# Making the sparse q, k and v of the later batches inside the main loop of a decoder layer

## What was changed

Before the loop only the four tiles of batch 0 are made. Each batch but the last makes the four tiles of the next one in its own second to fourth tile: piece i of tile j stands in slot 8 + 4j + i of the batch. The projection weights, the magnitudes and the selection get buffers of their own; q_t, k_t and v_s hold two batches and alternate. The projection is made in two parts through one bank of PSUM (psN), which the experts' hidden sums (up_ps) give up; these move into psC, and the cross-attention's scores, which use psC, get a wait for the last Gelu of the tile before. The last batch is written out behind a loop that now runs twice.

```diff
-        q_t = sb("q_t", [P, NC, B * T])
-        k_t = sb("k_t", [P, NC, B * T])
-        v_s = sb("v_s", [P, TILES, NH, VW])
+        q_t = sb("q_t", [P, NC, 2 * T])
+        k_t = sb("k_t", [P, NC, 2 * T])
+        v_s = sb("v_s", [P, 2 * QT, NH, VW])
+
+        w_qkv = sb("w_qkv", [P, NC, 3 * D])
...
-        up_ps = [psPU[:, 512 + j * D:512 + (j + 1) * D] for j in range(2)]
+        up_ps = [psC[:, 512 + j * D:512 + (j + 1) * D] for j in range(2)]
+        psN = psPU[:, 512:1024]
...
+                if now is not None and (isinstance(now[0], Linear) or now[0] < B - 1):
+                    g = SLOTS * now[1] + p - START
+                    for j in range(QT):
+                        pieces += upcoming(g - 4 * j, now[0], j)
                 in_order([*pieces, *first(p)])
...
-            with eng.Fori(1, B) as b:
+            with eng.Fori(1, B - 1) as b:
...
+            for qt in range(QT):
+                tile((B - 1, qt), *((B - 1, qt - j) if qt >= j else (B - 2, QT + qt - j) for j in (1, 2)))
...  GpSimd
-            with pool.Fori(1, TILES // 2) as i:
-                i = Linear(i)
-                selected(2 * i, 0)
-                selected(2 * i + 1, 1)
+            for t in range(2, QT):
+                selected(t, t % 2)
...
+                return {6: [(5.3, lambda: choose_next(u)), (23, lambda: keep_queries(u, k))],
+                        7: [(23, lambda: keep_values(u, b, j, k))]}.get(i, [])
...  ScalarE
+            def magnitudes(u, part, k):
+                lo, hi = ((0, 2 * D), (2 * D, 3 * D))[part]
+                act.wait_ge(n_proj, val(2 * u + (part + 1)))
+                if part == 0:
+                    wait(act, n_sel, SPREAD * (u - 1))
+                    wait(act, n_turn, u - 1)
+                nc.scalar.activation(raw_n[k][:, lo:hi], psN[:, 0:hi - lo], ACT.Copy).then_inc(n_raw, 1)
+                wait(act, n_dve, SPARSE * (u - 1) + 7)
+                nc.scalar.activation(mag_n[:, lo:hi], psN[:, 0:hi - lo], ACT.Abs).then_inc(n_raw, 1)
...
+                return {1: [(1.35, lambda: magnitudes(u, 0, k))], 2: [(1.35, lambda: magnitudes(u, 1, k))],
+                        8: [(1.4, lambda: kept_next(u, b, j))]}.get(i, [])
...  TensorE
+                return {0: [(5.7, lambda: project_next(u, b, j, 0))], 1: [(5.7, lambda: project_next(u, b, j, 1))],
+                        7: [(5.7, lambda: turn_next(u, j))]}.get(i, [])
...
             def scores2(c, b):
                 pe.wait_ge(g2_qt, val(NC * c + 2))
+                wait(pe, f_gelu, 2 * NE * c)
...  VectorE
-            with dve.Fori(1, TILES // 2) as i:
-                i = Linear(i)
-                sparsify(2 * i, 0)
-                sparsify(2 * i + 1, 1)
+            for t in range(2, QT):
+                sparsify(t, t % 2)
+
+            def sparse_next(u, lo, hi):
...
+                steps = (group_max, is_max, numbered, lambda: first(0), away, group_max, is_max, numbered, lambda: first(1))
+                for m in range(lo, hi):
+                    wait(dve, n_dve, base + m)
+                    if m == 0:
+                        dve.wait_ge(n_raw, val(4 * u + 4))
+                    if m in (3, 8):
+                        wait(dve, n_sel, SPREAD * u)
+                    steps[m]()
+
+            def upcoming(i, b, j):
+                u = QT * b + j
+                return {2: [(5.6, lambda: sparse_next(u, 0, 1)), (5.7, lambda: sparse_next(u, 1, 2))],
+                        3: [(5.6, lambda: sparse_next(u, 2, 3)), (5.7, lambda: sparse_next(u, 3, 4))],
+                        4: [(4.7, lambda: sparse_next(u, 4, 5)), (5.6, lambda: sparse_next(u, 5, 6)),
+                            (5.7, lambda: sparse_next(u, 6, 7))],
+                        5: [(5.6, lambda: sparse_next(u, 7, 8)), (5.7, lambda: sparse_next(u, 8, 9))]}.get(i, [])
```

More of the change, by code:

```diff
@@ L42 @@
 SEGMENTS = 13
+START = 8
+STEPS = 4 * QT + 5
 class Linear:
@@ L59, with half_of @@
     __radd__, __rmul__ = __add__, __mul__
+def half_of(b):
+    return Linear((b.reg + b.plus % 2) & 1) if isinstance(b, Linear) else b % 2
 def val(n):
@@ L111, in build @@
         half = sb("half", [P, 1])
-        q_t = sb("q_t", [P, NC, B * T])
-        k_t = sb("k_t", [P, NC, B * T])
-        v_s = sb("v_s", [P, TILES, NH, VW])
+        q_t = sb("q_t", [P, NC, 2 * T])
+        k_t = sb("k_t", [P, NC, 2 * T])
+        v_s = sb("v_s", [P, 2 * QT, NH, VW])
+        w_qkv = sb("w_qkv", [P, NC, 3 * D])
+        x_n = [sb(f"x_n{k}", [P, NC, P]) for k in range(2)]
+        raw_n = [sb(f"raw_n{k}", [P, 3 * D]) for k in range(2)]
+        mag_n = sb("mag_n", [P, 3 * D])
+        grp_n = sb("grp_n", [P, 3 * NH])
+        hit_n, nth_n, top1_n, top2_n = (sb(n, [P, 3 * D], BF16) for n in ("hit_n", "nth_n", "top1_n", "top2_n"))
+        same_n = sb("same_n", [P, 3 * D], BF16)
         k2_bd = sb("k2_bd", [P, B, NC, 8, CTX])
@@ L209, in build @@
         rstd_z = sb("rstd_z", [FIRST, 1])
-        w_qkv = S_all[:, :, :].rearrange("p k n -> p (k n)")[:, 0:NC * 3 * D].rearrange("p (c n) -> p c n", c=NC)
         flat_S = S_all[:, :, :].rearrange("p k n -> p (k n)")
@@ L218, in build @@
         halves = [flat_S[:, (NC + 1) * 3 * D:][:, j * 3 * D // 2:(j + 1) * 3 * D // 2] for j in range(4)]
-        hit, nth, sel, same_head = (t.bitcast(BF16)[:, 0:3 * D] for t in halves)
+        hit, nth, sel = (t.bitcast(BF16)[:, 0:3 * D] for t in halves[:3])
+        same_head = same_n
         top1, top2 = (t.bitcast(BF16)[:, 0:3 * D] for t in y)
@@ L234, in build @@
         gates_z = psC[:, 0:TWICE * FIRST].rearrange("p (e n) -> p e n", e=TWICE)
-        up_z = psC[:, 512:512 + TWICE * NC * FIRST].rearrange("p (e c n) -> p e c n", e=TWICE, c=NC)
+        up_z = psC[:, 256:256 + TWICE * NC * FIRST].rearrange("p (e c n) -> p e c n", e=TWICE, c=NC)
         values_ps = [(psB if b < 2 else psPU[:, 512:1024])[:, b % 2 * D:(b % 2 + 1) * D] for b in range(B)]
         sum_z = psS[0:NE, 0:2]
-        up_ps = [psPU[:, 512 + j * D:512 + (j + 1) * D] for j in range(2)]
+        up_ps = [psC[:, 512 + j * D:512 + (j + 1) * D] for j in range(2)]
+        psN = psPU[:, 512:1024]
         turn = psB[:, 0:D].rearrange("p (c n) -> p c n", c=NC)
@@ L302, in build @@
         out_done = sem("out_done")
+        ld_xn = [sem(f"ld_xn{k}") for k in range(2)]
+        n_proj, n_raw, n_dve, n_sel, n_turn, n_kept = (sem(n) for n in (
+            "n_proj", "n_raw", "n_dve", "n_sel", "n_turn", "n_kept"))
         gate_rows = nc.dram_tensor("gate_rows", (NE, P), F32).ap()
@@ L331, in in_order, with timeline @@
                 piece()
-        def timeline(eng, attention, segment, last, again, first=lambda p: []):
+        def timeline(eng, attention, segment, last, again, upcoming, first=lambda p: []):
             def slot(p, now, prev, before):
@@ L387, in _ @@
             sp.dma_start(ones[:, :], a["ones"]).then_inc(ld_const, 16)
-            with sp.Fori(0, TILES // 2 - 1) as i:
-                i = Linear(i)
-                for k in range(2):
-                    sp.wait_ge(a_proj, val(2 * i + (k + 1)))
-                    load_xt(2 * i + (k + 2), k)
+            for t in range(2, QT):
+                sp.wait_ge(a_proj, t - 1)
+                load_xt(t, t % 2)
             x_tiles = a["x"].rearrange("(t p) n -> p t n", p=P)
@@ L410, in spread_gates, with load_next, tile_io @@
                 sp.dma_start(gate_b[:, :, :], gate_rows.partition_broadcast(P)).then_inc(f_bc, 16)
-            for c in range(QT):
-                load_rows(c, c % 2)
-                if c >= 2:
+            def load_next(b, j):
+                u = QT * b + j
+                wait(sp, n_proj, 2 * (u - 1))
+                sp.dma_start(x_n[j % 2][:, :, :], a["x_t"].rearrange("(c p) n -> p c n", p=P)[:, :, ds((u + QT) * P, P)]
+                             ).then_inc(ld_xn[j % 2], 16)
+            def tile_io(b, qt, more):
+                c = QT * b + qt
+                load_rows(c, qt % 2)
+                if more and qt == 0:
+                    load_next(b, 0)
+                    load_next(b, 1)
+                if not isinstance(c, int) or c >= 2:
                     spread_gates(c - 2)
+                if more and qt in (1, 2):
+                    load_next(b, qt + 1)
+                if not isinstance(c, int) or c >= 2:
                     store(c - 2)
-            with sp.Fori(1, B) as b:
+            for qt in range(QT):
+                tile_io(0, qt, True)
+            with sp.Fori(1, B - 1) as b:
                 b = Linear(b)
                 for qt in range(QT):
-                    load_rows(QT * b + qt, qt % 2)
-                    spread_gates(QT * b + (qt - 2))
-                    store(QT * b + (qt - 2))
+                    tile_io(b, qt, True)
+            for qt in range(QT):
+                tile_io(B - 1, qt, False)
             spread_gates(TILES - 2)
@@ L463, in _, with choose_next, keep_queries, keep_values @@
             selected(1, 1)
-            with pool.Fori(1, TILES // 2) as i:
-                i = Linear(i)
```

(111 more changed lines are left out.)

## The program it belongs to

```python
q = _sparsify_last_dim_topk(proj(wq), feature_keep)   # per head of 16 features: the 2 largest by magnitude
k = _sparsify_last_dim_topk(proj(wk), feature_keep)
v = _sparsify_last_dim_topk(proj(wv), feature_keep)
scores = jnp.where(causal, -inf, q @ k.T / sqrt(16))
topk_vals, topk_idx = jax.lax.top_k(scores, 64)       # per row
attn = jax.nn.softmax(sparse_scores, axis=-1)         # of the 64 kept
x = _layernorm(x + (attn @ v) @ wo.T)
x = _layernorm(x + cross_attention(x, ctx))
x = _layernorm(x + experts(x))                        # 2 of 8 experts a row, in effect all are computed and gated
```

## The kernel as it stood

| | |
|---|---|
| time, median of 3 runs | 1846.59 us (1846.26 to 1852.48) |
| the profiled execution | 1836.56 us, span 1834.8 us |
| busy, VectorE (DVE) | 1457.9 us, 79% |
| busy, TensorE (PE) | 1209.2 us, 66% |
| busy, ScalarE (ACT) | 1068.6 us, 58% |
| busy, GpSimd (POOL) | 781.5 us, 43% |

### Profiler output for the unedited kernel

One profiled execution on the slowest core, in us unless ns is written; L12 is line 12 of the kernel. 1 busy time (PEld: TensorE's weight loads), 2 busy tenths in 40 slices (PEclk: granted clock), 3 DMA queues, 4 the chain that ended last, 5 costly groups with the idle time before them and its releaser, 6 DMA issues. The chain is left out here.

```text
span 1834.8 us, 30330 instructions
## 1 busy us (share of the span) xinstructions
PE 1209.2 (66%) x5451; PEld 905.5 (49%) x5451; DVE 1457.9 (79%) x3780; ACT 1068.6 (58%) x2906; POOL 781.5 (43%) x1364
## 2 busy tenths in 40 slices
PE   3444347886867687867537687967477778665386
PEld 2222135664646475645426465645355656353364
DVE  4998868789998768789898778899887687899911
ACT  1111166787746677678537676686456776766221
POOL 3344345554435365434225545343353645432232
PEclk7766656696756687768658686667566877776587
DMA  6000000000000000000000000000000000000000
GB/s 189 12 9 11 9 1 4 13 7 12 1 18 1 18 2 19 7 13 1 9 12 8 13 8 13 8 12 1 8 12 11 10 19 4 16 1 4 12 3 15
DMA packets 21900, 25.00 MB, mean 14 GB/s; under 512 B 3881, under 2 KB 19266, under 8 KB 21698
## 3 DMA queue, kind: packets, MB, share of 16 engines
q1 hardware_dynamic: 13840, 16.45, 2.7%
q10 hardware_dynamic: 7858, 6.46, 1.2%
HBM read 20.73 MB, written 2.17 MB: 12 GB/s over the span
## 5 line engine op out<-in xcount | busy, mean ns | idle before, releaser
L849 PE MATMUL psSF<-k_t,q_h 128*128 (+4 forms) x512 | 278.0, 650 | 112.4 <-ACT S_all L647 69.0
L485 POOL TENSOR_TENSOR prob<-S_all,keep 128x128 f32<-128x128 f32 (+3 forms) x256 | 219.4, 876 | 260.0 <-DVE keep L1157 253.1
L860 PE MATMUL psPU<-ident,prob 128*128 128x128 f32 x640 | 158.0, 376 | 216.3 <-POOL prob L485 202.4
L860 PEld LDWEIGHTS psPU<-ident,prob 128*128 128x128 f32 x640 | 98.4, 191 | 300.5 <-issue 196.3
L683 ACT ACTIVATE over<-S_all,thresh 128x128 bf16<-128x128 f32 (+3 forms) x256 | 141.8, 560 | 134.1 <-POOL thresh L512 102.1
L1143 DVE TENSOR_TENSOR_SCAN count<-mark 128x128 f32<-128x128 bf16 (+3 forms) x256 | 211.3, 866 | 0.2
L928 PE MATMUL psPU<-x_in,w 128*128 128x128 f32 x1024 | 187.4, 359 | 30.0 <-POOL x_in L527 29.7
L928 PEld LDWEIGHTS psPU<-x_in,w 128*128 128x128 f32 x1024 | 181.2, 272 | 43.4 <-POOL x_in L527 27.9
L870 PEld LDWEIGHTS psO<-v_s,prob_t 128*128 128x128 f32 x1280 | 196.2, 232 | 12.6 <-ACT prob_t L715 6.7
L870 PE MATMUL psO<-v_s,prob_t 128*128 (+1 forms) x1280 | 191.5, 288 | 4.3 <-ACT prob_t L715 4.3
L849 PEld LDWEIGHTS psSF<-k_t,q_h 128*128 128x128 f32 x512 | 112.1, 268 | 143.9 <-issue 133.0
(11 more groups left out here) (179 smaller groups left out, 2760.0 us busy)
## 6 DMA issues: line engine op xcount, KB each, us to landing
gate_b<-gate_rows SPq DMA_DIRECT2D x16, 512.0 KB, 3.6
w<-in_w ACTq DMA_DIRECT2D x2, 2048.0 KB
prob_t<-in_x_t SPq DMA_DIRECT2D x16, 128.0 KB, 2.1
x_rows<-in_x SPq DMA_DIRECT2D x16, 128.0 KB, 2.1
out<-fin SPq DMA_DIRECT2D x16, 128.0 KB
S_all<-in_w_qkv SPq DMA_DIRECT2D x1, 768.0 KB, 5.9
gate_b<-in_ctx_t ACTq DMA_DIRECT2D x4, 128.0 KB
head_rows<-in_head_rows SPq DMA_DIRECT2D x1, 512.0 KB
```

Source lines behind the costliest of these rows:

```text
L485: nc.gpsimd.tensor_tensor(prob[k][:, 0:W], S[(2 * p + k) % 8][:, 0:W], keep[k][:, 0:W], ALU.mult).then_inc(prob_ready, 1)
L849: nc.tensor.matmul(out, q_h[h % 4][:, :], k_t[:, h // 8, ds(b * T, W)], start=True, stop=False)
L860: mm = nc.tensor.transpose(psP[:, col + j * P:col + (j + 1) * P], prob[k][:, j * P:(j + 1) * P], ident[:, :])
```

## Expected

VectorE was taken to bound the kernel where the change acts. The terms -150 (head) + 136 (work returning) - 38 (waits filled) + 10 (Gelu wait) gave -42 us, from 1846.6 to about 1804 us, range 1770 to 1836.

## Timing with the edit

New time over old: 0.9654, so faster.

The changed kernel takes 1782.81 us (1778.53 to 1787.3, 4 runs) against 1846.83 us, a ratio of 0.9654 with a 95% interval of 0.9625 to 0.9684: faster by 64 us. Timed again on another occasion it took 1781.88 us against 1841.54 us, 0.9669 (0.964 to 0.9698).

The account below looks back on a forecast made before the run.

Parts of the forecast that it names:

- The head shrinks by 150 us: Head, where VectorE runs tile after tile: taking out twelve of sixteen tiles at 12.54 us each shortens it by 150 us.
- The instructions come back as 136 us of work: Main loop: the same nine VectorE instructions a tile return, 12 x 11.3 = 136 us, paid again unless hidden.
- Two thirds of three long waits are filled, 38 us: Second and third tile of a batch: pieces fill two thirds of VectorE's 18.9 us of waits, 3 x 12.6 = 38 us.
- The scores' wait for the last Gelu costs about 10 us: Second-layer scores, sharing PSUM with the expert's hidden sums, wait for the previous tile's last Gelu: 0.7 us, fifteen times.
- The work of the other engines has room: Moved work of engines other than VectorE: claimed to fit, with no cost put in the sum.
- The rival: Main loop: pieces fill nothing, 14 us gain remains, psC wait grows 3.5 us in fifteen tiles; about 1885 us; slower 0.08.

## Looking back

### Why the prediction was right, and where not

The range held the time, and the direction was right. The forecast gain of 42 us came out 18 to 22 us too small, and that it came so near is in part luck: it rests on terms that were wrong in opposite ways: some 23 us more of VectorE's work were hidden and 28 us came from the written-out batch, against some 28 us lost to the work of the other engines.

The main cause of the measured 60 to 64 us: twelve tiles leave a head in which VectorE alone set the pace (148.7 us by the trace) and come back in the main loop, where VectorE spent part of its time waiting for others (118.0 us more by the trace, for 154.3 us more of work). That is 30.7 us of the trace's 49.3 us. The rest is a by-product of the rewrite, which puts the last batch behind the loop as straight code: its stretch is 18.4 us shorter. Writing out the last batch alone, with the head untouched, took the kernel from 1842.75 to 1815.01 us, 28 us.

- **The head shrinks by 150 us.** Right: 148.7 us. From 120 to 140 us VectorE was busy 18.06 of 20 us, and no other engine more than 11.4.
- **The instructions come back as 136 us of work.** Right for the pieces: with them alone added in the loop, VectorE's busy time rose by 135.6 us. In the changed kernel it is 154.3 us over batches 0 to 2, since the instructions that were there before became longer as well.
- **Two thirds of three long waits are filled, 38 us.** The mechanism is right, the size was too small: those pieces, added alone, cost 74.5 us (give or take 15), so 61 us were hidden. The estimate counted three waits; five filled, from 77.5 to 10.6 us, and two of those five (for the attention's sums in psO, and for ScalarE's comparison with the threshold) had been left out.
- **The scores' wait for the last Gelu costs about 10 us.** Right in size: moving the hidden sums and adding the wait in the kernel before cost 12 us (6 to 17).
- **"The work of the other engines has room."** This is the step that failed to the slow side. The measured terms, -28 for the written-out batch, +74.5 for the pieces on VectorE, -149 for the head and +12 for the PSUM tile, make -90 us; the kernel gained 60 to 64. The 26 to 30 us between (give or take some 14 by the intervals) are what the projection, the copies, GpSimd's selection and the turns cost when they join. This is a difference that takes the terms as adding up; no run had them alone. The traces bear it out: batches 0 to 2 take 47 us longer than with VectorE's own pieces alone, the PSUM tile included. VectorE idles 26 us more of it (135.2 to 109.4 us): 11.8 us is a new wait for GpSimd's selection of the tile before, and the wait for psC is 8.8 us longer (12.9 to 4.1 us). And VectorE is busy 21 us more (1014.3 to 993.3 us) with as many instructions, some of which took longer while GpSimd's new multiplications ran (below).
- **The written-out last batch was not in the sum at all.** The prediction read the diff's loop bounds as bookkeeping. In the changed kernel the last batch, with no piece added, runs 18.4 us shorter at the same VectorE work (502.1 to 483.7 us). With all three looped batches written out and the head as it was, the kernel took 1772.25 us, 69 us less, which is more than the whole change: the engines ran the same computing instructions, and 6222 instructions fewer in all, most of them register operations.

The Trainium skill has a passage that fits, in "Advanced Engine Details and Errata", section "Sequencer Loop": an engine instruction goes into a queue and waits there for its semaphores, while a control instruction is executed by the sequencer itself. If register operations count among these control instructions, which no run here shows, they take the sequencer's time and the instructions behind them are queued later. The traces agree in what they show: a gap of 0.35 us before a memset in the loop, none worth listing written out. Which of the 6222 instructions cost how much was not measured.

The rival, that the pieces fill nothing and the psC wait grows by 3.5 us a tile, is ruled out: the pieces hid 61 us, the PSUM tile and its wait cost 12 us in all, and VectorE's wait for psC in batches 0 to 2 fell from 18.5 to 12.9 us. What was not run is the change with its last batch kept in the loop, or with all batches written out. So the 28 us stand for the kernel before, and 18.4 us for the changed one's trace, whose stretch also holds the PSUM tile's wait (alone in the kernel before, that made this stretch 4.5 us longer, 502.1 to 506.6 us). How much of the whole the by-product is, a third or nearly a half, is open.

### What to carry to other kernels

When a stage that one engine paces is moved beside a stage in which that engine waits for others, price the idle time by all waits for other engines in the stretch, not by the longest few, and set the neighbours' share of the moved work against it: here 61 us of the one engine's pieces were hidden and 26 to 30 us were lost again to the others'. Short pieces spread over the slots did better than the same pieces run together, by about 16 us, barely clear of the noise. And look at what a rewrite does to the code's form: where registers stand in waits and addresses, the loop itself may cost more than the work that is being rearranged, here 23 us a batch, 69 us in all, against 60 to 64 us for the whole change.

### What was not expected of the hardware

A pass of the loop, some 390 us long, cost 23 us more than the same code with constants, though the computing instructions are the same. With the last batch alone written out its stretch fell from 502.1 to 480.5 us at nearly the same granted clock (0.70 and 0.71). Of the 20 us less of VectorE's idle time there, 14 were gaps of a few tenths of a microsecond and 10 were waits of over 1 us; gaps of other lengths grew by 5 us.

More work on VectorE made GpSimd's own instructions longer, not only later. With nothing added to GpSimd, the multiplication that makes the queries of the attention heads rose from 455 to 651 ns, here without and with VectorE's twelve tiles (busy us, mean ns, idle before):

```profile
L482 POOL TENSOR_TENSOR q_h<-q_t,head_rows 128x128 f32<-128x128 f32 x185 | 80.5, 455 | 1.2 <-issue 1.2
```

```profile
L493 POOL TENSOR_TENSOR q_h<-q_t,head_rows 128x128 f32<-128x128 f32 x178 | 112.1, 651 | 0.9 <-issue 0.9
```

With the pieces, 51 of these multiplications in batches 0 to 2 overlapped one of VectorE's new instructions and took 1127 ns in the mean; the other 140 took 459 ns.

It goes the other way too. One and the same small VectorE instruction in batches 0 to 2, with VectorE's pieces alone and then in the changed kernel, where GpSimd multiplies by the selection as well:

```profile
L1203 DVE SCALAR_TENSOR_TENSOR wanted<-count,balance 128x2 f32<-128x2 f32 x91 | 15.0, 165 | 3.1
L1287 DVE SCALAR_TENSOR_TENSOR wanted<-count,balance 128x2 f32<-128x2 f32 x91 | 20.6, 227 | 3.1
```

Four of the 91 overlapped one of GpSimd's new multiplications and took 1488 ns in the mean, the other 87 took 169 ns.

The Trainium skill, "SBUF — State Buffer", section "SBUF: two separate sides", names a pair of ports that VectorE and GpSimd share as an exclusive lock, held for a whole instruction. These rows agree with it: what overlaps is lengthened, on either side. By how much each of the pieces holds GpSimd up was not taken apart.
